# Second layer's linear attention: the product of spread values and keys goes from VectorE to ScalarE and GpSimd

### Which function is being tuned?

```python
qkv = (x @ qkv_w.T).reshape(b, n, 3, H, HD).transpose(2, 0, 3, 1, 4)   # H = 16, HD = 8
q, k, v = (qkv[0], qkv[1], qkv[2])
phi_q = jax.nn.relu(q) + EPS
phi_k = jax.nn.relu(k) + EPS
kv = jnp.einsum('bhnd,bhne->bhnde', phi_k, v)
S = jnp.cumsum(kv, axis=2)
out = jnp.einsum('bhnd,bhnde->bhne', phi_q, S)
...
out = out / denom
return out.transpose(0, 2, 1, 3).reshape(b, n, c) @ proj_w.T
```

### Which lines change?

ACT copies each spread value out of PSUM into one of two new SBUF tiles (ve). POOL multiplies ve with phi_k into kv. DVE keeps the scan. POOL's order is product 0, 1, 2, z 0, product 3, z 1, and so on to product 7, z 5, z 6, z 7. The spread values get a ring of two PSUM banks of their own, filled by PE and freed by ACT; the other two banks stay with DVE for the two results of the tail. Some semaphores are merged with others to make room for new ones, in this layer's set-up and in the third layer's mixture; the order of work there stays as it was.

```diff
-        to_act, to_dve, ... = Ring(sem, "to_act", bank[0:1], F), Ring(sem, "to_dve", bank[1:5], HD + 2), \
+        to_act, to_dve, ... = Ring(sem, "to_act", bank[0:1], F), Ring(sem, "to_dve", bank[1:3], 2), \
...
+        spread_v = Ring(sem, "spread_v", bank[3:5], HD)
...
 # PE
-                    bank, turn = to_dve.job(b, par, VE + e)
-                    pe.wait_ge(to_dve.free, turn)
+                    bank, turn = spread_v.job(b, par, e)
+                    pe.wait_ge(spread_v.free, turn)
...
 # ACT
+            def keep(b, par, e):
+                bank, turn = spread_v.job(b, par, e)
+                act.wait_ge(spread_v.full, turn)
+                act.wait_ge(kv_ready, b * HD + (e + 1))
+                act.activation(ve[e % 2][:, :], bank[:, :], ACT.Copy).then_inc(spread_v.free, 1)
...
-                for f in range(F):
-                    ... Gelu of f
+                for e in range(HD):
+                    keep(b, par, e)
+                    if e % 2 == 1:
+                        ... Gelu of f = e // 2
...
 # POOL
+                def product(e):
+                    pool.wait_ge(spread_v.free, spread_v.drained(b, e))
+                    if e == 0:
+                        pool.wait_ge(qkv.free, qkv.drained(b, K))
+                    pool.wait_ge(sums_ready, b * HD + (e + 1))
+                    pool.tensor_tensor(kv[e % 3][:, :], ve[e % 2][:, :], phi_k[par][:, :], ALU.mult).then_inc(kv_ready, 1)
+                product(0)
+                product(1)
                 for e in range(HD):
+                    if e < HD - 2:
+                        product(e + 2)
                     if more and e == 2:
                         ln.gpsimd_rstd(pool, b + 1, k.minus_half[:, :])
-                    pool.wait_ge(sums_ready, b * HD + (e + 1))
+                    pool.wait_ge(sums_ready, b * HD + (e + 1) + 3)
...
 # DVE
-                def product(e):
-                    ...
-                    dve.tensor_tensor(kv[e % 3][:, :], bank[:, :], phi_k[par][:, :], ALU.mult).then_inc(to_dve.free, 1)
-                product(0)
                 for e in range(HD):
-                    if e < HD - 1:
-                        product(e + 1)
-                    dve.wait_ge(to_dve.free, to_dve.drained(b, VE + e))
+                    dve.wait_ge(kv_ready, b * HD + (e + 3))
```

More of the change, by code:

```diff
@@ L655, in layer1 @@
     F = 4
-    VE, Y, S = 0, HD, HD + 1
+    Y, S = 0, 1
     X, K, V, Q = range(4)
@@ L666, in layer1 @@
         phi_q, phi_k = pair("phi_q", [P, N]), pair("phi_k", [P, N])
-        kv, sums, z = ([sb(f"{name}{i}", [P, N]) for i in range(n)] for name, n in (("kv", 3), ("sums", DEEP), ("z", DEEP)))
+        ve, kv, sums, z = ([sb(f"{name}{i}", [P, N]) for i in range(n)]
+                           for name, n in (("ve", 2), ("kv", 3), ("sums", DEEP), ("z", DEEP)))
         oT, hT = sb("oT", [P, N]), sb("hT", [P, F, N])
@@ L677, in layer1 @@
         bank = banks(8)
-        to_act, to_dve, qkv, summed = Ring(sem, "to_act", bank[0:1], F), Ring(sem, "to_dve", bank[1:5], HD + 2), \
+        to_act, to_dve, qkv, summed = Ring(sem, "to_act", bank[0:1], F), Ring(sem, "to_dve", bank[1:3], 2), \
             Ring(sem, "qkv", bank[5:7], 4), Ring(sem, "summed", bank[7:8], 1)
+        spread_v = Ring(sem, "spread_v", bank[3:5], HD)
         scale_bank = bank[7]
-        per_head_done, spread_done, iota_done, abs_ready, exp_done, log_ready, scale_ready, scale_spread, scale_kept, split_ready, w_ready, \
+        per_head_done, spread_done, abs_ready, log_ready, scale_ready, scale_spread, scale_kept, split_ready, w_ready, \
             hi_ready, sums_ready, z_ready, g_ready, dve_setup, dve_own, summed_step = (sem(n) for n in (
-                "per_head_done", "spread_done", "iota_done", "abs_ready", "exp_done", "log_ready", "scale_ready",
+                "per_head_done", "spread_done", "abs_ready", "log_ready", "scale_ready",
                 "scale_spread", "scale_kept", "split_ready", "w_ready", "hi_ready", "sums_ready", "z_ready", "g_ready", "dve_setup", "dve_own",
                 "summed_step"))
+        kv_ready = sem("kv_ready")
         block = ctx.enter_context(nc.Block())
@@ L733, in body @@
                 for e in range(HD):
-                    bank, turn = to_dve.job(b, par, VE + e)
-                    pe.wait_ge(to_dve.free, turn)
+                    bank, turn = spread_v.job(b, par, e)
+                    pe.wait_ge(spread_v.free, turn)
                     pe.matmul(bank[:, :], spread_e[:, e, :], v_hi[:, :], start=True, stop=False)
-                    pe.matmul(bank[:, :], spread_e[:, e, :], v_lo[:, :], start=False, stop=True).then_inc(to_dve.full, 1)
+                    pe.matmul(bank[:, :], spread_e[:, e, :], v_lo[:, :], start=False, stop=True).then_inc(spread_v.full, 1)
                     if e % 2 == 1:
@@ L772, in _ @@
             to_act.open(act)
+            spread_v.open(act)
+            def keep(b, par, e):
[3 more added lines that the diff above has]
+                act.activation(ve[e % 2][:, :], bank[:, :], ACT.Copy).then_inc(spread_v.free, 1)
             def high(ring, nb, npar, job, dst):
@@ L780, in first @@
                 act.wait_ge(abs_ready, 1)
-                act.activation(ab_log[:, :], ab_abs[:, :], ACT.Exp, scale=-1.0).then_inc(exp_done, 1)
-                act.wait_ge(exp_done, 1)
+                act.activation(ab_log[:, :], ab_abs[:, :], ACT.Exp, scale=-1.0).then_inc(log_ready, 1)
+                act.wait_ge(log_ready, 1)
                 act.activation(ab_log[:, :], ab_log[:, :], ACT.Ln, bias=1.0).then_inc(log_ready, 1)
@@ L787, in body @@
             def body(b, par, more):
-                for f in range(F):
-                    bank, turn = to_act.job(b, par, f)
-                    act.wait_ge(to_act.full, turn)
-                    act.activation(hT[:, f, :], bank[:, :], ACT.Gelu, bias=k.col(V_B1 + f)).then_inc(to_act.free, 1)
+                for e in range(HD):
+                    keep(b, par, e)
+                    if e % 2 == 1:
+                        f = e // 2
+                        bank, turn = to_act.job(b, par, f)
+                        act.wait_ge(to_act.full, turn)
+                        act.activation(hT[:, f, :], bank[:, :], ACT.Gelu, bias=k.col(V_B1 + f)).then_inc(to_act.free, 1)
                 if more:
@@ L806, in first @@
                 head_mask(pool, spread_done, spread[:, :], True)
-                pool.iota(pos_int[:, :], [[1, N]], base=1, channel_multiplier=0).then_inc(iota_done, 1)
+                pool.iota(pos_int[:, :], [[1, N]], base=1, channel_multiplier=0).then_inc(spread_done, 1)
                 pool.sem_inc(summed_step, DEEP)
+                pool.sem_inc(kv_ready, 2)
             def body(b, par, more):
+                def product(e):
[6 more added lines that the diff above has]
+                product(1)
                 for e in range(HD):
+                    if e < HD - 2:
+                        product(e + 2)
                     if more and e == 2:
                         ln.gpsimd_rstd(pool, b + 1, k.minus_half[:, :])
-                    pool.wait_ge(sums_ready, b * HD + (e + 1))
+                    pool.wait_ge(sums_ready, b * HD + (e + 1) + 3)
                     pool.wait_ge(summed_step, b * HD + (e + 1))
@@ L839, in project @@
                 phi(Q, phi_q)
+            dve.sem_inc(sums_ready, 3)
             setup = Chain(dve, dve_setup, 11)
@@ L867, in scales @@
                 ab = k.alpha_beta
-                dve.wait_ge(log_ready, 1)
+                dve.wait_ge(log_ready, 2)
                 setup.link(dve.scalar_tensor_tensor(ab_abs[:, :], ab[:, :], 0.0, ab_log[:, :], ALU.max, ALU.add))
@@ L874, in denominators @@
             def denominators():
-                dve.wait_ge(iota_done, 1)
+                dve.wait_ge(spread_done, 4)
                 setup.link(dve.tensor_copy(pos[:, :], pos_int[:, :]))
@@ L1753, in layer2_mixture @@
         turn_full, turn_free, cw_parted, select_step = (sem(n) for n in ("turn_full", "turn_free", "cw_parted", "select_step"))
-        tie_done, xc_ready, x_high, h_high, low_dve, low_pool, centred, sigma_ready, cw_ready, bias_sum, bias_kept, acc_step, \
+        xc_ready, x_high, h_high, low_dve, low_pool, centred, sigma_ready, cw_ready, bias_sum, bias_kept, acc_step, \
             acc_ready, dve_own, w1_in, w1_high, w1_split, w2_in, w2_high, w2_split = (
-                sem(n) for n in ("tie_done", "xc_ready", "x_high", "h_high", "low_dve", "low_pool", "centred", "sigma_ready",
+                sem(n) for n in ("xc_ready", "x_high", "h_high", "low_dve", "low_pool", "centred", "sigma_ready",
                                  "cw_ready", "bias_sum", "bias_kept", "acc_step", "acc_ready", "dve_own", "w1_in", "w1_high",
@@ L1859, in ahead @@
                 hidden(0, 0, 0, 0)
-                pe.wait_ge(select_step, 6)
+                pe.wait_ge(select_step, 8)
             def hidden(s, layer, par, e):
@@ L1971, in ahead @@
             def ahead():
```

(10 more changed lines are left out.)

### What did one profiled run look like?

One profiled execution on the slowest core, in us unless ns is written; L12 is line 12 of the kernel. 1 busy time (PEld: TensorE's weight loads), 2 busy tenths in 40 slices (PEclk: granted clock), 3 DMA queues, 4 the chain that ended last, 5 costly groups with the idle time before them and its releaser, 6 DMA issues. The chain is left out here.

```text
span 2509.8 us, 42158 instructions
## 1 busy us (share of the span) xinstructions
PE 2187.9 (87%) x11340; PEld 1454.7 (58%) x11340; DVE 1896.6 (76%) x4319; ACT 1558.0 (62%) x3013; POOL 854.5 (34%) x748
## 2 busy tenths in 40 slices
PE   5889778777999989699989999999997588888878
PEld 3444445543333333388878877887886355656547
DVE  4778888877887788487788777768876677777756
ACT  2444322215777777578768867877886366666654
POOL 1222133340000000255565655546555233333331
PEclk8999998987999999899999999999998699999989
DMA  3000000000000000110010001000000000000001
GB/s 84 1 0 0 1 0 0 0 1 1 1 2 0 1 0 0 34 34 0 1 34 0 0 1 34 0 0 1 1 0 1 17 18 21 19 21 19 22 5 34
DMA packets 22491, 25.77 MB, mean 10 GB/s; under 512 B 4029, under 2 KB 12874, under 8 KB 22346
## 3 DMA queue, kind: packets, MB, share of 16 engines
q1 hardware_dynamic: 18314, 20.79, 3.1%
q10 hardware_dynamic: 4032, 3.38, 0.5%
HBM read 13.67 MB, written 2.10 MB: 6 GB/s over the span
## 5 line engine op out<-in xcount | busy, mean ns | idle before, releaser
L1442 ACT ACTIVATE a_probs<-a_bank 128x512 f32<-128x512 f32 (+3 forms) x1024 | 480.1, 521 | 178.2 <-PE a_bank L1257 84.4
L1963 ACT ACTIVATE moe_h<-moe_bank,moe_bias 128x512 f32<-128x512 f32 x512 | 344.7, 681 | 89.2 <-PE moe_bank L1871 88.8
L1639 DVE TENSOR_REDUCE a_maxima<-a_best_scores 128x2 f32<-128x1024 f32 x256 | 304.1, 1222 | 76.6 <-PE a_best_scores L1236 76.5
L2009 POOL TENSOR_TENSOR moe_h_lo<-moe_h,moe_h_hi 128x512 fp32r<-128x512 f32 x192 | 285.1, 1492 | 192.5 <-ACT moe_h_hi L1957 192.5
L2123 DVE TENSOR_TENSOR moe_h_lo<-moe_h,moe_h_hi 128x512 fp32r<-128x512 f32 x320 | 236.8, 757 | 144.4 <-ACT moe_h_hi L1957 144.4
L1957 ACT ACTIVATE moe_h_hi<-moe_h 128x512 fp32r<-128x512 f32 x512 | 307.4, 628 | 48.9 <-DVE moe_v L2173 48.9
L1635 DVE CUSTOM_DVE_ANT_0 a_best_scores<-a_best_scores,a_after_q 128x512 f32<-128x512 f32 (+3 forms) x512 | 240.0, 519 | 119.0 <-PE a_best_scores L1233 113.2
L1271 PE MATMUL a_bank<-a_probs,a_vaug 128*32 128x512 f32 (+3 forms) x2048 | 240.7, 543 | 9.7 <-ACT a_oT L1404 6.3
L128 POOL TENSOR_TENSOR all_ln_rstd<-all_ln_var,all_minus_half 128x4 f32<-128x4 f32 x74 | 75.8, 1025 | 458.9 <-DVE all_ln_var L117 454.5
L1869 PE MATMUL moe_bank<-moe_x_hi,moe_w_hi 128*128 128x512 f32 x512 | 212.4, 415 | 0.1
L1871 PE MATMUL moe_bank<-moe_x_hi,moe_w_lo 128*128 128x512 f32 x512 | 204.0, 399 | 0.0
(11 more groups left out here) (324 smaller groups left out, 4760.8 us busy)
## 6 DMA issues: line engine op xcount, KB each, us to landing
a_k_one<-a_k_st SPq DMA_DIRECT2D x128, 64.0 KB, 2.0
moe_w<-L_ffn_w SPq DMA_DIRECT2D x4, 1024.0 KB, 5.4
out<-all_x SPq DMA_DIRECT2D x8, 256.0 KB, 2.3
load_raw<-L_ffn_We SPq DMA_DIRECT2D x1, 512.0 KB
all_w<-L_ffn_w ACTq DMA_DIRECT2D x2, 256.0 KB
all_w_hidden<-L_attn_W_hidden ACTq DMA_DIRECT2D x1, 256.0 KB
load_raw<-L_attn_qkv_w SPq DMA_DIRECT2D x1, 192.0 KB
load_raw<-L_attn_W_qkv SPq DMA_DIRECT2D x1, 192.0 KB
```

Of the source, the lines that this page charges most:

```text
L1442: act.activation(probs[kt][:, h, weights(kt, rows(kt))], bank[:, rows(kt)], ACT.Exp, scale=SCALE)\
L1639: last = dve.tensor_reduce(maxima[ug % 2][:, qt, h0:h1 + 1, ROW_MAX], bank, AX_X, ALU.max)
L1963: act.activation(h[:, f, :], bank[:, :], ACT.Gelu, bias=bias[par][:, e * F + f:e * F + f + 1])\
L2009: pool.tensor_tensor(h_lo[e % 2][:, f, :], h[:, f, :], h_hi[e % 2][:, f, :].bitcast(F32), ALU.subtract)\
```

### How long did it take before?

| what | value |
|---|---|
| time, median of 3 runs | 2507.69 us (2504.88 to 2511.43) |
| the profiled execution | 2511.54 us, span 2509.8 us |
| DVE, ACT, POOL busy, whole span | 1896.6, 1558.0, 854.5 us |
| one batch of this layer (345 to 376 us): busy PE, DVE, ACT, POOL | 24.12, 26.51, 7.83, 12.00 of 31 us |

### What happened to the run time?

Change in run time: +1.7%.

The kernel takes 2552.04 us after the change (median of 4 runs, 2550.13 to 2554.89) against 2509.56 us before (4 runs, 2504.88 to 2515.67): a ratio of 1.017, 95% interval 1.0152 to 1.0188. It is slower by 42.5 us.

A forecast was written before the change was run, and what follows sets the result against it. The prediction took scan and z in turn, not DVE's busy time, to bound the layer. 81 us more for POOL's product, less 28 to 36 given back, left about 48: 2556 us, between 2530 and 2585 in 8 of 10 cases.

The forecast's parts named there:

- scan and z exclude each other: DVE's scan and POOL's z hardly overlap; one waits for the other, giving a period of 2.43 us for each e.
- DVE's product of 0.67 us was hidden: In the loop before, DVE's product, read from PSUM, is hidden in the 2.43 us period.
- POOL's product would lock out the scan as z does: On POOL, the product of two SBUF tiles should take 1.27 us as z does, and shut out DVE's scan likewise.
- the period would become 3.70 us for each value, 81 us in all: POOL's loop: 1.27 + 1.27 + 1.16 = 3.70 us, 1.27 more, 8 times in each of 8 batches.
- the 1.16 us of idle per value: POOL's idle time in each period, 1.16 us, kept unchanged in the forecast period of 3.70 us.
- 28 to 36 us would come back: Given back over all batches by early products and the layer norm in DVE's idle time: 28 to 36 us.
- the head start of two products: Products 0 and 1 can run in POOL's 9.92 us between a batch's last z and the next one's first.
- the hidden layer norm: The next batch's layer norm, DVE work that stretched the loop, fits into DVE's new idle time.
- 3.5 to 4.5 had been counted: Us given back per batch by the early products and the layer norm together.
- 6 had been forecast: Net growth of a batch, some 6 us, after what is given back.
- The forecast of 48 us more: Net slowdown of about 48 us: 81 us more, less the 28 to 36 given back.

### Why was the prediction right, and where its terms were off?

**The main cause.** The kernel became slower by 42.5 us because the product, once on POOL with two SBUF inputs, takes turns with DVE's scan, which reads the kv tile as both of its inputs, instead of running beside it. With a memset of the same length (1268 ns) in place of the product, which reads no SBUF, the kernel took 2516.91 us, 35 us less than the changed kernel's 2552.04 and within 0.35% of the kernel before. With the product cut to 8 columns and all else kept, it took 2491.74. So of the 42.5 us some 35 went with the turn-taking of product and scan (38 by the ratios to the kernel before, 1.017 and 1.0019, times 2510). The rest, about 5 us by the ratio of 1.0019, is what remains when POOL has two instructions of 1.26 us for each value and only z shuts the scan out.

POOL's time is not free either. A batch took 30.7 us before the change, 36.2 after it, 31.2 with the memset and 27.8 with the product of 8 columns. From the memset to the product it is 5.0 us, of which 4.0 lie in the loop over a batch's eight values (23.4 to 27.4) and 1.0 in the tail between the loops, whose matmuls ran slower (below). From the product of 8 columns to the memset it is 3.4 us, which go with POOL's mere time. This part hardly shows in the sum only because the rest of the change saves nearly as much: 2.9 us a batch, from 30.7 to 27.8.

The Trainium skill, "SBUF — State Buffer", section "Who interferes with whom", says that a DVE instruction with two SBUF inputs contends with a GpSimd instruction that reads SBUF and not with one that only writes it. These runs agree: a scan took 1.22 us beside a memset, and two of them took 4.41 among products.

**That scan and z exclude each other, and that this sets the period before: right by the rows, though no run took z away.** The step from z to z was 2.43 us, 1.27 of z and 1.16 of idle. DVE looked like the bound by busy time (1592 ns of scan and 673 of product a value), but 0.7 us of most scans was waiting for POOL: a scan took 1.22 us alone and 1.92 behind a z.

**That DVE's product of 0.67 us was hidden, so that taking it off DVE would gain nothing by itself: not settled.** Without DVE's product and with hardly any on POOL, the kernel was 20.8 us faster than before (2491.74 against 2512.52), and from the first z of the second batch to the end of its last took 17.0 us instead of 20.0. The prediction had a gain of this kind among what would come back, from the layer norm; how much of the 20.8 us is the layer norm and how much the product itself was not taken apart. The change had this gain in it and paid more than it for the product on POOL.

**That POOL's product would lock out the scan as z does: right.** The first two scans of the second batch took 4.41 us beside products and 2.43 beside memsets.

**That the period would become 3.70 us for each value, 81 us in all: too large.** POOL's product and z take 1.59 and 1.73 us in the mean, 3.31 together, with hardly a gap between them. The forecast carried over the 1.16 us of idle per value in full. What shows is 3.31 - 2 x 1.26 = 0.79 us for each value. Two things account for a part of it. Before the change a scan ended 1.07 us after a z and the next z began 1.16 after it; when POOL has its next instruction waiting, the 0.09 between them no longer shows. And one scan of a batch, the fifth, ran beside POOL's 128x4 power without being shut out, in 1.22 us; it cost the z behind it 0.2 us. By an estimate from these rows that is some 1.6 of the 3.0 us by which eight values at 0.79 us fall short of eight at 1.16; the rest was not taken apart. The loop of a batch took 27.4 us, against 8 x 3.70 = 29.6.

**That 28 to 36 us would come back, from the head start of two products and the hidden layer norm: right in kind, too large as well.** The idle time of POOL between batches fell by only 1.9 us, from 10.7 to 8.8, though two products of 1.26 moved into its front end. The layer norm's two stretches, of about 0.8 and 1.3 us a batch, are hidden now, but POOL's 1.0 us for the norm's power lies in its own full queue instead. With the product cut to 8 columns, all that the change gives back came to 2.9 us a batch, where 3.5 to 4.5 had been counted.

So the loop grew by 7.4 us (20.0 to 27.4), 1.9 came back, and a batch is longer by 5.5 (30.73 to 36.24) where 6 had been forecast. The two errors have opposite signs, and it is luck that they nearly cancel in the sum.

Part of the tail is worth a look. The timeline of PE after the change has the tail's 32 feed-forward matmuls at two lengths:

```profile
372.64 5.36 PE L756 MATMUL l_bank<-all_w,l_hT 128*128 128x128 f32 x32
```

```profile
409.43 3.73 PE L756 MATMUL l_bank<-all_w,l_hT 128*128 128x128 f32 x32
```

And the windows of just those stretches (busy time of PE, its weight loads, DVE, ACT and POOL, then the granted clock):

```profile
372.70:378.00 5.30, 5.30 (x34) 5.30 (x33) 0.59 (x2) 0.00 (x0) 2.30 (x2) 0.68 0.00 0
409.50:413.10 3.60, 3.60 (x34) 3.60 (x33) 0.58 (x1) 0.00 (x0) 2.29 (x2) 1.00 0.00 0
```

At a granted clock of 1.00, that is 2.4 GHz, the tail's matmuls take 3.73 us, and the next batch's first product comes after 7.8 us of POOL idle; where part of the stretch is at 1.2 GHz (0.68 in the mean), they take up to 5.36, and the idle time is 9.4. The kernel before has both lengths too, but a mean of 4.34 us over its batches against 4.82 after; with the memset and with the product of 8 columns the mean is 3.74. PE waits longer for z in the slower loop (70.7 us ahead of the matmuls that add z up, 46.7 before); that this is what lowers the clock wasn't tried.

**The layer grew by 46.9 us, the kernel by 42.5.** From the first layer's last update of x to its own last one, the layer takes 259.9 us in the profiled execution before (293.33 to 553.18) and 306.8 in that after (293.99 to 600.74); with the memset it takes 264.5. The forecast of 48 us more, which had only this layer in view, came closer to the layer's time than to the kernel's.

```profile
553.18 0.69 DVE L942 TENSOR_TENSOR all_x<-all_x,l_sg 128x512 f32<-128x512 f32 x1
```

```profile
600.74 0.69 DVE L957 TENSOR_TENSOR all_x<-all_x,l_sg 128x512 f32<-128x512 f32 x1
```

The next layer's attention, where the order of work is the same, gave 9 us back in this pair: from that update to the first copy of the layer behind it (1031.4 and 1069.8) it took 469 us in place of 478. A stretch of 60 us in the middle of it, before:

```profile
734.00:794.00 60.00, 54.98 (x330) 21.55 (x326) 47.00 (x62) 43.77 (x84) 1.62 (x2) 0.91 0.00 1
```

and the stretch that answers to it after:

```profile
782.00:842.00 60.00, 54.82 (x359) 21.83 (x360) 50.11 (x68) 45.71 (x88) 1.62 (x2) 1.00 0.00 0
```

359 matmuls at a granted clock of 1.00 against 330 at 0.91. The difference goes with the clock, and what lowered the clock there is open. This is no effect of the change that one could count on: with the product on DVE from the copy, and with the memset, that stage took 478 us again, and with the product of 8 columns 469.

### What carries over to other kernels?

Before a two-input instruction goes to POOL, look at what DVE runs at that moment. If that has two SBUF inputs as well, the two take turns, and POOL's idle time does not hide the new instruction: here eight products of 1.26 us made POOL's loop 7.3 us longer than eight of 8 columns did (20.1 to 27.4 us), of which 3.3 were POOL's mere time and 4.0 the turn-taking. Copying an operand out of PSUM first makes it worse, as it turns an instruction that ran free (0.67 us, hidden) into one that takes turns: even back on DVE, the product from the copy made the loop 1.3 us longer and the kernel 14.6 us slower. A duration that comes in two sizes for one shape, 1.22 and 1.92 us for the scan, is the sign to look for, and busy time then overstates both engines.

### What did the runs show of the hardware that had not been expected?

- Short DVE instructions can pay more for POOL than long ones. The four instructions of the layer norm's scaling took 4.92 us after the change (2.06 before, with one z in the way): each waited for a whole POOL instruction. They began during a z of 360.94 to 362.41 and ended, at 366.18, behind the third POOL instruction after it. POOL was not held up by them: the two products and two z's from 362.37 on took 1.26 to 1.29 each.
- In the run with the memset those four took 4.98 us, although the scan ran beside the memset freely: the scaling, with one SBUF tile in and one out, waits for a POOL instruction that only writes. The last of the four shows it: it began at 358.28, as a z ended and a memset began (358.27 to 359.57), and took 1.36 us. So it ended 0.07 us after the memset. The scan behind it, recorded from 358.54, took 1.21 us all the same. The Trainium skill, "SBUF — State Buffer", section "Who interferes with whom", says that `tensor_scalar` can enter modes that contend with GpSimd; the 1.36 us of this one agree.
- POOL's power on 128x4 values lasts 1.00 us and has SBUF inputs, and yet a scan that began 0.16 us into it (360.12) took 1.22, as if alone. The Trainium skill, "SBUF — State Buffer", section "SBUF: two separate sides", says that of a DVE instruction with two SBUF inputs and a GpSimd instruction that reads SBUF, the one that starts first holds the ports they share for the whole instruction; here the measurement decides: for this power of few elements, POOL's busy time is not the time in which it shuts the scan out.
